# One flamingo block on one core: a table of chains and pitches replaced by a table of places, and filler matmuls in the tail

### What does this kernel compute?

```
x = x + tanh(g_xattn[0]) * attention(layernorm(x), ctx)          # 1 head of 128
x = x + tanh(g_ffn[0])   * ffn_fp4(layernorm(x))                 # silu gate, blocks of 16 rounded to FP4, width 352
x = x + tanh(g_xattn[1]) * mlp(attention(layernorm(x), ctx))     # 16 heads of 8
x = x + tanh(g_ffn[1])   * moe(layernorm(x))                     # router to 1 of 8 experts, width 512
```

### What does the change do?

The chains and START go. Each step now has its four places, one for each batch, in one list of 668, and ORDER is that list in order of place. The order on all five engines changes. On TensorE matmuls are added whose result nobody reads (128x512 in bf16, into psG): one ahead of each of e3_0 to e3_7 of the last batch, 24 in the last batch's tail by the table BUSY, 22 ahead of the wait for the plan and 18 behind it, 72 in all. In a step they stand ahead of the step's own wait.

```diff
-CHAINS = {
+PLACES = {
     "A": [
-        (-5.5, "ctxT"), (-3.5, "k0"), (-2.5, "a_stat"), (-1, "a_ln"), (1, "aT"), (0.5, "w_scale"), (3.5, "q0"),
+        (1, 32, 87, 148, "ctxT"), (3, 38, 92, 158, "k0"), (2, 36, 85, 175, "a_stat"), (4, 41, 93, 184, "a_ln"),
+        (5, 48, 95, 190, "aT"), (0, 26, 28, 29, "w_scale"), (6, 51, 101, 203, "q0"), (7, 27, 177, 612, "w_norm"),
...
-START = {"A": [0, 26, 58, 90], "B": [0, 32, 64, 96], "C": [0, 32, 64, 96]}
...
-    steps = [(START[c][b] + s, i, b, n) for c in CHAINS for i, (s, n) in enumerate(CHAINS[c]) for b in range(B)]
-    return [(b, n) for _, _, b, n in sorted(steps)]
+    steps = [(x[b], b, x[-1]) for chain in PLACES.values() for x in chain for b in range(B)]
+    return [(b, n) for _, b, n in sorted(steps)]
...
+        def keep_busy(n):
+
+            for _ in range(n):
+                mm(psG[:, :], onesb[:, :], k1p[:, 0:LK])
+
+        BUSY = {"oT0": 1, "oT1": 2, "outT": 2, "w1": 1, "w2": 3, "dT": 10, "logit": 1, "rank": 4}
...
+            def busy_first(name, n):
+                then = s[name]
+
+                def f(b):
+                    if b == B - 1:
+                        if name == "e3_0":
+                            pe.wait_ge(*bact.after(b, "q1a"))
+                            pe.wait_ge(*k1_parts.after(b, "k1c"))
+                        keep_busy(n)
+                    then(b)
+
+                s[name] = f
+
+            for name in [f"e3_{i}" for i in range(8)]:
+                busy_first(name, 1)
+            for name in BUSY:
+                busy_first(name, BUSY[name])
             walk(s)
 
             pe.wait_ge(ew_loaded, 16)
             pe.wait_ge(b_rows_loaded, 48)
+            keep_busy(22)
             pe.wait_ge(plan_dve, PLAN)
             experts = {0: tile_expert(pe, 0), 1: tile_expert(pe, 1)}
+            keep_busy(18)
             pe_turn(pe, 0)
```

More of the change, by code:

```diff
@@ L43 @@
             (0, "hqT1"), (0, "cT"), (1, "aT"), (1, "q0"), (1, "s0")]
-CHAINS = {
+PLACES = {
     "A": [
-        (-5.5, "ctxT"), (-3.5, "k0"), (-2.5, "a_stat"), (-1, "a_ln"), (1, "aT"), (0.5, "w_scale"), (3.5, "q0"),
[4 rows of a table removed]
-        (19.5, "b_stat"), (22, "b_ln"), (23, "xq_amax"), (23, "xq_inv"), (25, "xq_exp"), (25, "xq_magic"),
[21 rows of a table removed]
-        (132.5, "d_ln"), (135.5, "dT"), (137.5, "logit"), (137.5, "equal"), (137.5, "prefer"), (137.5, "first"),
-        (137.5, "choose"), (138.5, "route"), (138.5, "gate"), (141, "rank"), (139.5, "dest")],
+        (1, 32, 87, 148, "ctxT"), (3, 38, 92, 158, "k0"), (2, 36, 85, 175, "a_stat"), (4, 41, 93, 184, "a_ln"),
+        (5, 48, 95, 190, "aT"), (0, 26, 28, 29, "w_scale"), (6, 51, 101, 203, "q0"), (7, 27, 177, 612, "w_norm"),
+        (9, 54, 110, 224, "s0"), (8, 30, 62, 544, "w_magic"), (10, 39, 98, 165, "v0"), (11, 56, 112, 233, "pT0"),
+        (12, 33, 136, 466, "w_add"), (17, 60, 122, 240, "pv0"), (13, 217, 298, 346, "w_sub"),
[5 rows of a table added]
+        (34, 84, 154, 285, "b_stat"), (37, 90, 149, 288, "b_ln"), (40, 99, 200, 294, "xq_amax"),
+        (42, 102, 205, 305, "xq_inv"), (43, 103, 213, 314, "xq_exp"), (44, 104, 215, 318, "xq_magic"),
+        (45, 105, 216, 320, "xq_add"), (49, 107, 219, 330, "xq_sub"), (50, 100, 228, 351, "xqT"),
[7 rows of a table added]
+        (89, 183, 319, 447, "c_stat"), (94, 189, 329, 451, "c_ln"), (96, 197, 335, 457, "cT"),
[33 rows of a table added]
+        (358, 496, 592, 656, "w2"), (361, 505, 593, 657, "d_stat"), (369, 509, 614, 653, "d_ln"),
+        (377, 521, 619, 658, "dT"), (386, 526, 623, 659, "logit"), (391, 527, 625, 660, "equal"),
+        (394, 528, 626, 661, "prefer"), (419, 529, 635, 662, "first"), (426, 530, 641, 663, "choose"),
+        (431, 535, 642, 664, "route"), (440, 538, 644, 665, "gate"), (450, 557, 646, 666, "rank"),
+        (476, 573, 627, 667, "dest"),],
 }
-START = {"A": [0, 26, 58, 90], "B": [0, 32, 64, 96], "C": [0, 32, 64, 96]}
 def in_order():
-    steps = [(START[c][b] + s, i, b, n) for c in CHAINS for i, (s, n) in enumerate(CHAINS[c]) for b in range(B)]
-    return [(b, n) for _, _, b, n in sorted(steps)]
+    steps = [(x[b], b, x[-1]) for chain in PLACES.values() for x in chain for b in range(B)]
+    return [(b, n) for _, b, n in sorted(steps)]
 ORDER = in_order()
```

### What does the profiler show before the change?

One profiled execution on the slowest core, in us unless ns is written; L12 is line 12 of the kernel. 1 busy time (PEld: TensorE's weight loads), 2 busy tenths in 40 slices (PEclk: granted clock), 3 DMA queues, 4 the chain that ended last, 5 costly groups with the idle time before them and its releaser, 6 DMA issues.

```text
span 326.9 us, 7075 instructions
## 1 busy us (share of the span) xinstructions
PE 252.8 (77%) x2617; PEld 138.1 (42%) x2617; DVE 196.1 (60%) x509; ACT 158.8 (49%) x371; POOL 97.7 (30%) x224
## 2 busy tenths in 40 slices
PE   3667566686786999998987999898897762099994
PEld 1235234232432343644334544344443221089993
DVE  6956775437987488797898676766663013412221
ACT  2237324452447466585563676646574313045451
POOL 6005314432256121452242241231032001213443
PEclk9999599569989899999996999979997755579998
DMA  4699892742041310052010212103000000498200
GB/s 108 177 270 323 275 314 81 238 126 51 2 134 37 86 28 11 4 172 83 6 38 1 85 28 82 40 33 77 1 3 35 0 0 0 152 322 262 73 13 9
DMA packets 30031, 30.88 MB, mean 94 GB/s; under 512 B 5445, under 2 KB 25116, under 8 KB 29998
## 3 DMA queue, kind: packets, MB, share of 16 engines
q1 hardware_dynamic: 18029, 16.06, 17.6%
q10 hardware_dynamic: 11104, 12.78, 11.8%
q0 software_dynamic: 864, 1.59, 1.4%
HBM read 15.28 MB, written 15.42 MB: 94 GB/s over the span
## 4 chain that ended last, share of the span: by engine, by line
PE 49%; DVE 26%; ACT 9%; POOL 7%; issue 5%; DMA 3%; POOLq 0%; ACTq 0%; DVEq 0%; SPq 0%
PE psC L558 11%; DVE nmx L1449 8%; PE psB L558 8%; PE psA L558 7%; PE psG L563 5%; PE psX L563 5%; PE psD L563 4%; ACT pT L1114 3%; PE psG L558 3%; POOL rstd L1660 2%; PE psD L569 1%; DMA qs<-nmT 1%; DVE stat L1222 1%; DVE q_add L1266 1%; ACT ln_b L957 1%
## 5 line engine op out<-in xcount | busy, mean ns | idle before, releaser
L1449 DVE TENSOR_REDUCE nmx<-psB 128x1 f32<-128x512 f32 x128 | 82.8, 679 | 26.4 <-PE psB L558 25.7
L1114 ACT ACTIVATE pT<-psA 128x512 f32<-128x512 f32 x128 | 71.9, 599 | 15.2 <-PE psA L558 13.9
L558 PE MATMUL psB<-ks,qs 112*128 112x512 bf16 x128 | 49.0, 397 | 8.6 <-DVE nmx L1449 8.2
L558 PE MATMUL psA<-qs,ks 115*128 115x256 bf16 x256 | 49.8, 280 | 6.1 <-ACT pT L1114 4.1
L558 PE MATMUL psC<-pT,v_live 128*32 128x256 f32 x512 | 35.9, 428 | 0.7 <-ACT pT L1114 0.7
L558 PEld LDWEIGHTS psA<-qs,ks 115*128 115x128 bf16 x256 | 20.2, 99 | 32.4 <-ACT pT L1114 12.8
L558 PEld LDWEIGHTS psB<-ks,qs 112*128 112x128 bf16 x128 | 12.2, 99 | 28.9 <-DVE nmx L1449 20.0
L558 PEld LDWEIGHTS psC<-pT,v_live 128*32 128x32 f32 x512 | 16.9, 122 | 15.7 <-issue 7.5
L1865 POOL DMA_INDIRECT out_rows<-pT x15 | 14.7, 983 | 29.5 <-DVE pT L1557 29.2
L1161 ACT ACTIVATE pT<-psA,b_tiles 128x128 f32<-128x128 f32 x32 | 9.1, 368 | 19.4 <-issue 12.4
L1046 ACT ACTIVATE p<-psD,nmx 128x512 f32<-128x512 f32 x8 | 5.5, 687 | 25.7 <-DVE nmx L1298 25.7
(11 more groups left out here) (227 smaller groups left out, 471.9 us busy)
## 6 DMA issues: line engine op xcount, KB each, us to landing
row_dram<-ou ACTq DMA_DIRECT2D x13, 650.0 KB, 6.5
w1s<-in_L_ffn_W ACTq DMA_DIRECT2D x15, 256.0 KB, 4.0
ks<-k_parts SPq DMA_DIRECT2D x16, 192.0 KB, 3.2
pT<-row_dram SPq DMA_DIRECT2D x15, 130.0 KB, 4.0
k_parts<-k1p SPq DMA_DIRECT2D x4, 384.0 KB, 3.2
qs<-q_parts SPq DMA_DIRECT2D x16, 96.0 KB, 3.4
k_parts<-k1p SPq DMA_DIRECT2D x4, 256.0 KB, 3.3
ctx_in<-in_ctx SPq DMA_DIRECT2D x4, 192.0 KB, 2.9
```

Of the source, the lines that this page charges most:

```text
L558: return nc.tensor.matmul(o, l, r, start=start, stop=stop, **k)
L1114: nc.scalar.activation(pT[:, o:o + 512], psA[:, (i % 2) * 512:(i % 2) * 512 + 512], ACT.Exp).then_inc(*probs.step(b, f"e{g}_{i}"))
L1449: nc.vector.tensor_reduce(nmx[:, col:col + 1], psB[:, (i % 2) * 512:(i % 2) * 512 + 512], AX_X, ALU.max, negate=True).then_inc(*maxima.ste ...
```

### How fast was the old version?

| what | us |
|---|---|
| median of 3 runs | 330.3 (328.2 to 335.27) |
| the profiled execution, its own time | 328.96 |
| its span, first to last instruction | 326.9 |
| busy: PE, DVE, ACT, POOL | 252.8, 196.1, 158.8, 97.7 |

### What was predicted before the run?

A chain bounds the kernel up to about 81 us, then TensorE, busy 145.95 of 166.9 us, and nothing overlaps from 248.2. Terms sum to -13.5 from 328.96, giving 315.5, stated as 316 us against the median; range 304 to 328.

### What happened to the run time?

The kernel now needs 6.6% less time.

The changed kernel takes 308.7 us (median of 4 runs, 305.7 to 312.0) against 332.6 for the kernel before beside it; the ratio is 0.934, with a 95% interval of 0.926 to 0.942. The profiled execution takes 305.70 us, its span is 303.8 (326.9 before). So 23.1 us of span have to be found.

The account below looks back on a forecast made before the run.

Parts of the forecast that it names:

- rival (a): More gain: dense stretch loses 16 us, other gains reach their ends; -25.5 us, 303.5 us; chance 0.12.
- Term 1: Start: VectorE waits for weights at w_scale.0, first maximum 5.9 us later; end of attention 0 +6.5 us.
- Term 2: Feed-forward 0 and attention 1: hqT0.0 comes ahead of three of five TensorE steps; -4.0 us at xqT.1.
- Term 3: First scores: s0_0.0 ahead of s1.2 fills TensorE's wait for x1; -3.0 us, or nothing if operands' transfer is late.
- Term 4: Dense stretch: spreading batch 0's expert choice, and work ahead of batch 2's maximum, save 7 us at most; -8 altogether.
- 5, last attention's end: End of the last attention: values2.3 and values3.3 at full clock save 3.06 us, less 0.5 for lost cover; -2.5.
- 6, tail: Tail: fillers keep the clock at 2.4 GHz, w1, w2 and small steps save 3.1 us; some wait stays empty; -2.5.
- 7, experts' start: Wait before the first expert: 40 fillers fit, ScalarE's eight weight loads give cover and hide any gain; 0 us.
- (b): Start is paid and little else: dense stretch swaps waits, tail clock stays low; -2.5 us, 326.5; chance 0.20 with all within 2%.
- (c): Slower by the start: 8.1 us run through to the end, feed-forward 0 held by rounding; 338.4 us; chance 0.06.
- (d): Slower by fillers: at the lower clock they delay the first expert up to 10.8 us; 327 to 338 us; chance 0.04.
- (e): TensorE has more room: dense stretch could shrink to VectorE's 125.97 us, 40.9 us less; 283 us; chance 0.03.

Follow-up runs that it names:

- bunched: New kernel with batch 0's prefer, first and choose directly behind equal, and batch 3's last rounding steps of each half directly behind the first: 316.8 us, 0.961.
- store_late: New kernel with q1_store.0 put back directly ahead of load0.0 on SyncE's queue: 303.8 us, 0.917 of the kernel before.
- choice_late: Old order with the new kernel's fillers, eight steps of batch 0's expert choice moved to later places among batch 2's maxima: 322.4 us, 0.968.
- old_then_new: Old order for every step ahead of batch 0's first score, new order for the rest, fillers as in the new kernel: 304.0 us.
- old_v30_new: Old order up to batch 0's last values step (values3.0), new order for the rest, fillers as in the new kernel: 309.1 us, 0.939.
- no_fillers: New kernel with all 72 filler matmuls taken away: 314.9 us, 0.947 of the kernel before.
- old_order_fillers: Kernel before, its order of all steps kept, with the new kernel's fillers added: 325.7 us, 0.984 of the kernel before.
- start_fill: New kernel with q1_store.0 and w_scale.0 both put back late, plus 86 small matmuls ahead of TensorE's waits in batch 0: 297.6 us, 0.896.
- weights_behind: New kernel with w_scale.0 on VectorE again behind a_stat.0 and the clearing of qs and ks: 308.4 us, 0.932 of the kernel before.

### Why was the prediction right, and which terms were not?

The time lies in the range. The sum of the terms was -13.5 us, the profiled execution lost 23.3, more than that and nearer to rival (a)'s 25.5. Term by term, from the traces:

| term | predicted | ends | measured |
|---|---|---|---|
| 1 and 2, up to xqT.1 | +2.5 | -0.1 to +8.1 | 0.0 |
| 3, first score | -3.0 | 0 to -3.2 | +2.9 |
| 4, dense stretch | -8 | 0 to -16 | -20.4 |
| 5, last attention's end | -2.5 | +0.5 to -3.1 | -2.2 |
| 6, tail | -2.5 | 0 to -3.1 | -2.4 |
| 7, experts' start | 0 | | 0, and -1.1 in the experts |

**Term 1** has the mechanism right: w_scale.0 starts at 9.41 behind 4.29 us of waiting, and the first maximum at 21.81 (21.7 predicted). The size at the end of attention 0 was too large for this execution: the second x1 is at 33.29 against 28.70, 4.6 us and not 6.5, because pv0.0 and s1.0 took 1.08 and 1.04 us where they took 1.94 each before. In bunched, with the same instructions up to there, it comes at 38.20. So the size hangs on when the clock rises, which the term had not counted. That everything of feed-forward 0 hangs on this was half the truth: taking the delay away alone gives 0.3 us in the medians (308.7 to 308.4) and 1.9 beside the late store (303.8 to 301.9), within what medians of different groups can tell; taking it away with a filled start gives 6.2 us (303.8 to 297.6).

**Term 2** holds: GpSimd has hq0 ready at 53.68, and hqT0.0 runs at 53.74. By the rows it paid 4.6 us, as much as the start lost; no run changes this place by itself.

**Term 3** failed, with the wrong sign. The step is "nothing if the transfer of their operands is late. The row at 81.36 shows no wait for it, so I take -3.0". The row is of the old order. q1_store.0 had been moved ahead of three other shares on SyncE's queue, which now stand between it and load0.0, and I hadn't laid their issues end to end. These are 7.5 us from store to load against 2.75. With the store put back (store_late) the first score is at 78.62, 2.7 us earlier than before the change, as the term had it; at the end that is worth 1.9 us by the traces and 4.9 by the medians.

**Term 4** was right in its mechanism (short waits go, and with them the lower clock) and off in size, beyond its own end. I had the pool: 20.95 us idle and 8.3 at the lower clock. I took two places as the gain and of the other 22 us only "a few", since VectorE was three quarters busy. After the change VectorE is busy for 124.4 of 146.5 us, 85%, and its maxima hold TensorE up for 1.9 us in all. A mean share of 75% was no bound. 20.4 of the 29.2 us came, 11.5 as idle time and 8.9 as shorter busy time while the clock rose from 0.95 to 0.99. The first of the two places that I named was not the greater part of batch 1's 10 us: choice_late and bunched put it at 1.8 to 2.8. The second, in batch 2, wasn't tried by itself. What else does it is not settled down to single steps. By old_then_new the gain is made inside the dense stretch, and by old_v30_new most of batch 1's behind values3.0. In batch 1 it is nine waits, 0.25 to 2.09 us long, for five kinds of work of VectorE and ScalarE, that are gone together, and 4.0 us of busy time at the lower clock. Which engine's order carries that stays open: the five queues wait for each other in the order of one list, and none of them was exchanged alone.

**Terms 5, 6 and 7** hold, w1 at 1.07 us among them (the row of 1.07 that term 6 calls batch 1's is batch 2's). no_fillers shows that the fillers do it. At 0.22 us apiece none ran at the lower level, and behind most groups TensorE still stands idle (0.16 us ahead of oT0.3, 1.49 ahead of dT.3), so these cost nothing. The eight among the exponentials and the last 18 end without an idle row behind them; their price by itself is not shown, only that of all together, which is a gain of 4.7 to 5.9 us. What I left out is that the experts, too, start at full clock (1.1 us).

**Rivals.** (a) comes nearest, in the total and in the dense stretch (-16); its ends of the other terms weren't met. (b) and (c) took the start for lost; it was paid by term 2. (d) is out, by old_order_fillers. (e) is out: the stretch is 146.5 us long and not 126. By the rule of the Trainium skill ("Perfetto Trace Analysis", section "Identifying the Most-Contended Engine") the weight loads' busy share would be a measure: it rose from 43% to 48%, and there were 9.4 us of idle time left to take. In batch 1's stretch TensorE had 0.4 us of idle time left at a share of 53% (18.62 of 34.85). The idle rows told what could be had.

The errors of terms 3 and 4 have opposite signs (+5.9 and -12.4), so the total looks better than its parts. store_late, in which the first of the two errors is put right, measures 303.8 us, below the range: that the time fell inside it owes something to luck.

**A faster version.** start_fill beats both kernels: 297.6 us, 3.6% below the new kernel's 308.7, which was measured in another group (ratios to the kernel before: 0.896 and 0.934).

### What carries over to other kernels?

A dense stretch's pool is its idle time plus its work at the lower clock. Here an order that reached every batch took 20 of the 29 us, so don't count on a few places alone, and don't take another engine's mean busy share (75% here) as a bound. When a store and its load move in a queue, lay out every issue that comes to stand between them. TensorE's waits near the start can be worth filling like those of the tail, and an edit that shortens the start is judged only with its clock beside it.

### What did the runs show of the hardware?

The granted clock in the records doesn't show TensorE's level at the start. In the new kernel s0.0 and v0.0 take 1.93 and 1.92 us between 19 and 23 us, at a granted clock of 1.00. s1.0 and v1.0, of the same shapes, take 1.04 and 1.08 us between 27 and 29, at the same 1.00:

```profile
17.00:23.00 6.00, 3.63 (x40) 1.77 (x40) 5.86 (x8) 0.94 (x2) 0.00 (x0) 1.00 0.56 135
26.50:29.20 2.70, 2.48 (x50) 1.56 (x46) 0.81 (x4) 0.88 (x2) 1.16 (x1) 1.00 1.05 323
```

The longer times are those that the same shapes take in weights_behind at a granted clock of 0.50 (1.94 for s1.0 and for v1.0). In bunched, whose instructions up to there are the same, the change comes more than ten microseconds later, with 1.00 shown throughout:

```profile
26.27 1.93 PE L601 MATMUL psD<-v,p0T 128*32 128x128 f32 x32
...
30.78 1.94 PE L601 MATMUL psD<-k0T,q0T 128*32 128x512 f32 x8
...
36.13 1.93 PE L601 MATMUL psD<-v,p0T 128*32 128x128 f32 x32 [0.68 <-ACT p0T L1117]
```

In store_late, again with the same instructions there, it comes at 28.1. The first score of the new kernel and of bunched differs by 4.6 us (84.30 and 88.88), that of no_fillers by 1.8 (86.14), without any difference in the instructions up to there. So profiles of two kernels are better compared stretch by stretch than by their totals, and a level is better read from the duration of a known shape than from the clock's row. The Trainium skill ("TensorE: Matmul & The Clock Gate", section "Seeing it yourself") warns that the clock's events in a trace have been seen to be unreliable on this chip; these rows agree.
